# One load for four, one store for two, and the score maximum moved ahead of a transpose in a perceiver layer

## The diff under test

The values of the 257th rows of a group come in one transfer with a repeated source in place of four; the two groups of a pair are stored in one transfer in place of two, with the semaphore counts to match; and in each loop stage VectorE takes the maximum of the scores ahead of turning the second half of the context, and ahead of the weights of the small attention.

```diff
             def last_value(g):
                 at_least(pool, S["oT_tr"], g)
-                pool.wait_ge(last_row_ld[g % 2], 16 * BG * (g // 2 + 1))
+                pool.wait_ge(last_row_ld[g % 2], 16 * (g // 2 + 1))
...
             def load_last(g, b):
-                for j in range(BG):
-                    sp.dma_start(ctx_last[j * T:(j + 1) * T, b, :],
-                                 c_in[bass.ds(g * BG + j, 1), CF, :].to_broadcast([T, D])).then_inc(last_row_ld[b], 16)
+                sp.dma_start(ctx_last[:, b, :],
+                             c_in[bass.ds(g * BG, BG), CF:C, :].to_broadcast([BG, T, D])).then_inc(last_row_ld[b], 16)
...
             def keep(q):
                 sp.wait_ge(S["prob_r"], q + 1)
-                for i in range(2):
-                    sp.dma_start(by_token[bass.ds((2 * q + i) * P, P), :], rows_out[:, 2 * (q % 2) + i, :]
-                                 ).then_inc(rows_st[q % 2], 16)
+                sp.dma_start(by_token[bass.ds(2 * q * P, 2 * P), :].rearrange("(i p) r -> p i r", i=2),
+                             rows_out[:, 2 * (q % 2):2 * (q % 2) + 2, :]).then_inc(rows_st[q % 2], 16)
...
             def load_tokens(w, blocks=None):
...
-                    sp.wait_ge(rows_st[i], 16 + 32 * ((pairs + 1 - i) // 2))
+                    sp.wait_ge(rows_st[i], 16 + 16 * ((pairs + 1 - i) // 2))
...
             def residual_out(g):
                 v.wait_ge(S["gelu_r"], g + 1)
-                v.wait_ge(rows_st[g // 2 % 2], 16 + 32 * (g // 4))
+                v.wait_ge(rows_st[g // 2 % 2], 16 + 16 * (g // 4))
...
                 if s >= 2:
                     residual_moments(s - 2)
+                score_max(s - 1)
                 ctx_turned(s, 1)
                 if s >= 3:
                     inverse_sumB(s - 3)
                     weights(s - 3)
-                score_max(s - 1)
                 if s >= 6:
```

## What the kernel has to compute

```python
# x: (64, 32, 256), ctx: (64, 257, 256); xn = layernorm(x)
Q, K, V = xn @ Wq + bq, ctx @ Wk + bk, ctx @ Wv + bv
probs = softmax(Q @ cos(K @ Wr + br).T)          # over 257 context rows
x = x + probs @ V
x = x + attn_top8(layernorm(x))                  # causal, 32 x 32, gelu at its end
p, e = max and argmax of softmax(layernorm(x) @ Wr_ffn)     # per token
x = x + p * (gelu(layernorm(x) @ W1[e] + b1[e]) @ W2[e] + b2[e])
```

## Where the time went without the edit

| | |
|---|---|
| time, median of 3 | 442.62 us (442.11 to 442.75) |
| profiled execution, its time | 442.84 us |
| its span | 440.7 us |
| granted TensorE clock, mean | 0.984 |
| TensorE busy | 408.8 us (93%) |
| VectorE busy | 249.6 us (57%) |
| ScalarE busy | 255.3 us (58%) |
| GpSimd busy | 235.0 us (53%) |

### One profiled run, no edit

The page is one execution under the profiler, slowest core; times in us unless marked ns, Lnnn a source line. Parts: engine busy times, 40 slices in busy tenths (PEclk is TensorE's granted clock), DMA queues, the critical chain, the costliest instruction groups (busy, mean ns, idle before and its releaser), DMA issues.

```text
span 440.7 us, 10438 instructions
## 1 busy us (share of the span) xinstructions
PE 408.8 (93%) x3121; PEld 282.4 (64%) x3121; DVE 249.6 (57%) x808; ACT 255.3 (58%) x582; POOL 235.0 (53%) x458
## 2 busy tenths in 40 slices
PE   7975999999999999999998889988999999999991
PEld 7432445454455554555444567877999999999991
DVE  2635777879889898898988665650222222122210
ACT  1384677989888888888878745442333232324240
POOL 0750657667788787887867767442222232223010
PEclk9996999999999999999999999998999999999998
DMA  9796989798988978879897625864965556564000
GB/s 175 164 273 167 237 234 275 181 276 193 274 156 206 274 193 263 196 176 272 251 239 264 217 80 178 243 220 127 355 186 209 189 187 206 185 217 172 25 0 2
DMA packets 119450, 87.46 MB, mean 198 GB/s; under 512 B 78622, under 2 KB 109088, under 8 KB 119268
## 3 DMA queue, kind: packets, MB, share of 16 engines
q1 hardware_dynamic: 111460, 75.96, 62.3%
q0 software_dynamic: 3744, 9.46, 6.3%
q10 hardware_dynamic: 4192, 1.38, 1.6%
HBM read 79.15 MB, written 8.53 MB: 199 GB/s over the span
## 4 chain that ended last, share of the span: by engine, by line
PE 79%; DMA 5%; issue 4%; SPq 4%; DVE 3%; POOL 2%; ACT 1%; DVEq 0%; POOLq 0%; ACTq 0%
PE pT L1500 17%; PE pK L1513 16%; PE pK L1475 11%; PE pT L1475 10%; PE b L1420 5%; PE b L1659 4%; DMA f_row<-rows_by_token,token_i 3%; PE b L1619 3%; PE b L1554 3%; PE b L1598 3%; PE b L1648 2%; SPq L575 2%; PE b L1581 2%; DMA token_i<-tokens_by_expert 1%; PE pT L1426 1%
## 5 line engine op out<-in xcount | busy, mean ns | idle before, releaser
L1272 ACT ACTIVATE XF<-pT,b_now 128x128 f32<-128x128 f32 x184 | 52.4, 368 | 102.6 <-PE pT L1500 102.6
L1500 PE MATMUL pT<-XF,stage 128*128 128x128 f32 x736 | 88.6, 278 | 1.3 <-issue 1.3
L1500 PEld LDWEIGHTS pT<-XF,stage 128*128 128x128 f32 x736 | 87.5, 195 | 3.2 <-issue 2.2
L1513 PE MATMUL pK<-W,XF 128*128 x368 | 84.7, 381 | 2.6 <-issue 1.8
L1513 PEld LDWEIGHTS pK<-W,XF 128*128 128x128 f32 x368 | 67.6, 190 | 11.2 <-issue 3.2
L1475 PE MATMUL pK<-stage,Wkr 128*128 128x512 f32 x128 | 61.9, 609 | 0.0
L1475 PE MATMUL pT<-stage,Wkr 128*128 128x512 f32 x128 | 60.4, 594 | 1.1 <-DVE stage L726 1.1
L415 POOL DMA_INDIRECT out_dram<-XF,token_i x23 | 23.1, 1002 | 69.0 <-DVE XF L913 65.9
L1247 ACT ACTIVATE stage<-stage 128x512 f32<-128x512 f32 x64 | 40.6, 635 | 15.0 <-DVE stage L787 14.7
L787 DVE TENSOR_TENSOR stage<-stage 128x512 f32<-128x512 f32 x64 | 47.3, 739 | 0.9 <-issue 0.2
L409 POOL DMA_INDIRECT f_row<-rows_by_token,token_i x23 | 23.8, 1036 | 44.1 <-DMA out_dram<-XF,token_i 30.9
(11 more groups left out here) (196 smaller groups left out, 666.2 us busy)
## 6 DMA issues: line engine op xcount, KB each, us to landing
stage<-in_L_ffn_W_dram SPq DMA_DIRECT2D x23, 1024.0 KB, 5.2
stage<-in_ctx_dram SPq DMA_DIRECT2D x32, 512.0 KB, 5.1
XF<-in_ctx_dram SPq DMA_DIRECT2D x248, 64.0 KB, 2.9
W<-in_L_ffn_W_dram SPq DMA_DIRECT2D x8, 1024.0 KB, 6.6
rows_by_token<-rows_out SPq DMA_DIRECT2D x16, 256.5 KB
ctx_last<-in_ctx_dram SPq DMA_DIRECT2D x64, 32.0 KB, 4.5
X<-in_x_dram SPq DMA_DIRECT2D x1, 1536.0 KB, 8.6
tokens_by_expert<-no_token POOLq DMA_DIRECT2D x2, 576.0 KB, 5.1
```

The costliest lines, as they stand in the source:

```text
L1272: ins = act.activation(f_hT[b][:, n * P:(n + 1) * P], pT[i][:, (n % 4) * P:(n % 4 + 1) * P], ACT.Gelu, bias=b1_now[:, b, n:n + 1])
L1500: mm = pe.matmul(pT[i][:, (n % 4) * P:(n % 4 + 1) * P], W1[q][:, c, n * P:(n + 1) * P], f_inT[:, q % 2, c * P:(c + 1) * P], start=c == 0, ...
L1513: mm = pe.matmul(p_out, f_hT[q % 2][:, n * P:(n + 1) * P], W2[:, bass.ds(e, 1), n, :].rearrange("p o d -> p (o d)"), start=n == 0, stop=n ...
```

## Expected

TensorE was taken to set the pace through the loop over the groups. 442.6 + 6.5 (delay in the loop) + 1 (last stage) - 0.5 (earlier gathers) = 449.6 us, range 445.0 to 453.5.

## Timing with the edit

Slower: a run takes 0.73% more time than it did.

The kernel with the change takes 446.52 us, the median of 27 runs (443.17 to 450.74); the kernel before, timed beside it, takes 442.62 us (441.29 to 446.21). The ratio is 1.0073, with a 95% interval of 1.0052 to 1.0094: 3.2 us slower (2.3 to 4.2). The change was forecast slower, but by 7 us and at 449.6 us.

The account below looks back on a forecast made before the run.

Parts of the forecast that it names:

- The delay in the loop: In the loop, the mean of the values ends later and TensorE waits: 5 x 0.8 + 5 x 0.5 = 6.5 us.
- the last stage, the fifteenth: Last loop stage: it places tokens ahead of the first gathers, for which TensorE already waits; 1 us more.
- The earlier stages, without routing: Stages before the sixth: without routing, slack of 1.2 us swallows most of the delay.
- the term for what lies behind the loop: At the loop's end: joined stores may bring late gathers forward, out of 5.0 us of waits; 0.5 us taken off.
- The joined load: SyncE's queue in the loop: one load for four saves 2 us a group, but nobody waits for that queue there.
- The rival, that VectorE's small idle times would swallow the delay: Ahead of the mean; the shorter queue also takes a microsecond off gather waits, ending at 441.6 us; chance of faster 0.06.

## Review

### Why the forecast had the direction right and the size wrong

**The main cause of the slowdown is the maximum of the scores put ahead of the transpose of the second half.** With that move alone the kernel was 5.5 us slower (interval 2.9 to 8.2). With the maximum ahead of the weights only, and the transpose left in front of it, it was 0.8 us faster, within the noise (2.2 us faster to 0.7 slower). The maximum cannot start before TensorE has the scores. So VectorE idled 1.9 us in a stage where it had idled 0.45 us, and the 1.2 us transpose that had filled that time delayed the mean of the values, for which TensorE then waited.

**The delay in the loop was forecast well in its mechanism, and in its total partly by luck.** The forecast held that the mean would end about 0.7 us after TensorE wants it, that each even stage from the sixth on would lose 0.8 us and each odd one 0.5 us, and that the last stage, the fifteenth, would lose 1 us more: 7.5 us. The trace shows 7.15 us over these ten stages. The five even stages lost 0.53 to 0.67 us each, 3.15 us in place of 4.0. Stages 9 and 13 lost 0.41 and 0.35 us, and the last one 0.78 us in place of 1.5. The last one was meant to lose more for the first gathered rows, but TensorE's wait for them did not grow (1.22 us before, 1.15 after). Stages 7 and 11 lost 1.25 and 1.21 us, because TensorE also waited 0.85 us in each for GpSimd's normalisation of the output rows. The forecast did not name that wait; without it the ten stages would have lost about 5.5 us (an estimate: 7.15 less twice 0.85). With the move alone the wait came in stage 7 only, so in stage 11 the later order is not the whole of it. There two of GpSimd's operations took 0.88 and 1.07 us in place of 0.57 each, and why is open. The earlier stages, without routing, lost little, as forecast: 0.3 us in all. The waits for the mean need neither the joined load nor the joined store, since the kernel with the move alone has the same ones.

**The step that failed is the term for what lies behind the loop.** The forecast took off only 0.5 us there, for later gathers that come sooner, and the trace shows 2.6 us. Behind the last scores the profiled execution was 2.6 us shorter than before (196.2 against 198.8 us). Of these, 1.7 us are shorter waits of TensorE for gathered rows (2.1 against 3.8 us), and most of the rest are shorter idle times for which the profile names no releaser. The joined store bears part of it: alone it made the kernel 1.5 us faster (interval 3.1 us faster to 0.1 slower), and in its trace that part was 2.0 us shorter while the stages of the loop stayed as they were to 0.12 us. With the move of the maximum alone that part was 1.1 us shorter; why was not tested.

**Part of the gap stays open.** The pair of traces is 4.9 us apart, and over many runs the change came to only 3.2 us (2.3 to 4.2). The profiled execution after took 447.77 us, 1.25 us over its median, and the one before 0.2 us over its own; where the other executions were shorter no trace shows. Each kernel was traced once. The part behind the last scores took 195.8 to 198.8 us in the eight kernels traced, with 0.2 to 4.5 us of waits for gathered rows, and the kernel before had the longest. How much of that belongs to the kernel and how much to the one execution is not known. The 5.5 us for the order less the 1.5 us for the store make 4.0 us, which the measured 3.2 us fits within the intervals.

**The joined load was misread.** The forecast counted issues: one in place of four saves 2 us in a queue that nobody waits for, so it neither costs nor gains. The issue did get shorter (0.56 against 1.90 us in most stages). But with the joined load alone the sixteen transfers behind it took 10.43 us to issue in one stage against 7.94, VectorE waited 9.2 us for their blocks in the loop against 1.8, and the kernel was 2.0 us slower (interval 0 to 4.0). A group's packets beyond its rows fell from 64 to 4, which fits 4 DMA engines for the joined load and 16 for each of the four, if each engine used leaves one. With the whole change VectorE turns the second half only after the scores, and no wait for these blocks shows in the loop: stages 6 to 14 took 132.25 us, against 131.46 us with the move alone. So the load's cost is hidden behind the order's, and the two do not add. That the few engines are what holds back the issues behind was not measured by itself. Without any such load the sixteen took 8.0 to 9.2 us from 74 us on, and VectorE did not wait, but there they also started later behind the context rows (2.35 us against 1.65), so that the closer spacing is to blame isn't ruled out.

**The rival, that VectorE's small idle times would swallow the delay,** holds for a small part: 1.53 us of work went behind the maximum, and the mean came 1.18 us later. The 0.8 us by which TensorE used to come after the mean took up most of that, and in the even stages what was left, 0.35 us, is the wait that the trace shows.

### What to carry to other kernels

Before an operation is moved ahead in an in-order queue, look at whether its input is there: one that already starts when its input arrives gains nothing, and whatever it passes is taken out of free time and put on the path. When several transfers are joined, look at the slowest dimension of both sides, not only at the number of issues: here one load with 4 sequences in that place was issued faster than the four it replaced, and the sixteen transfers behind it took 2.5 us longer. Price a stretch that hangs on gathers from several executions: the kernel before took 441.29 to 446.21 us over 27 runs, and its one trace cannot tell which waits vary.

### What the runs showed of the hardware that was not expected

- In two stages two GpSimd operations that took 0.57 us each before took 0.88 and 1.07 us after, and TensorE waited 0.85 us for them; with the maximum moved alone only one of the two stages showed it.
- A joined load of 128 KB with 4 sequences as the slowest source dimension leaves 4 packets beyond its rows, and loads and stores with 32 or 128 there leave 16 each (959 packets fewer for 16 joined loads, 128 fewer for 8 joined stores).
- With the joined load alone, an issue of the same 64 KB transfer on SyncE's queue took from 0.31 to 2.75 us (0.31 to 1.57 us before; the median is 0.46 and 0.45 us). The joined load's own issue took 0.56 us, and the time showed at the transfers behind it: 10.43 us for sixteen against 7.94. Single long issues came without any joined load too, up to 2.15 us where these loads were left out.
- The granted clock fell from 1.00 to 0.66 in the stretch of 300 to 305 us before the change, right behind a 3.4 us wait of TensorE, which means part of it at 1.2 GHz in place of 2.4. After the change, with a wait of 2.1 us up to 306.03 us, it stayed at 1.00, and such a fall (0.66) came at 260 to 265 us instead, just behind idle times of TensorE of 0.97 and 0.68 us. From 50 to 260 us it was 1.00 in both traces, and behind the last scores its mean was 0.98 before and 0.97 after, so the clock isn't what separates the two.
